# Wide attention with stacked high and low parts, the last feed-forward's first gates alone, and expert numbers read among tiles

### Which function is being tuned?

```python
# layer 1, attention: DIM_HEAD = 64
q = (xn @ w_q).reshape(B, SQ, 16, 64)
k, v = jnp.split(context @ w_kv, 2, axis=-1)      # then heads as for q
scores = jnp.einsum('bqhd,bkhd->bhqk', q * 64 ** -0.5, k)
out = jnp.einsum('bhqk,bkhd->bqhd', jax.nn.softmax(scores, -1), v).reshape(B, SQ, 1024)
x = x + tanh(g_xattn[1]) * ((out @ w_out + b_out) * jnp.tanh(gate[0]))
# layer 2, feed-forward: each token through its own expert
idx = jnp.argmax(x @ Wr + br, -1)
# layer 3, feed-forward
p = softmax(x @ router_w);  best, which = top_k(p, 4);  best = best / best.sum(-1)
y = sum over the four of best * (gelu(x @ up_w[e]) @ down_w[e])
```

### Which lines change?

In the wide attention ScalarE and VectorE write the high and low parts of a pair's K and Q into one tile, and DMA copies them into a stack for each head: K high and Q high on partitions 0 to 63, K high and Q low on 64 to 127, and K low on 0 to 63. One matmul over 128 partitions and one over 64 replace three. Projections run three pairs ahead, the scale goes into Wq, and the clearing of the row table in DRAM moves to the first feed-forward. The 23 expert numbers are read at the start of layer 2's feed-forward (11) and among its tiles (12). Layer 3's feed-forward makes the gates of the first 512 tokens first and those of the others after the second expert's low parts. Four blocks clear old semaphores after their first GpSimd work. The shift rows of layer 3's attention are set once, in layer 2's feed-forward. Cut to its core:

```diff
-                pe.wait_ge(expert_ready, 1)
-                R.own_expert = [pe.value_load(R.ex[0:1, i:i + 1], min_val=0, max_val=E - 1) for i in range(SORTED_TILES)]
...
-                v.tensor_copy(R.ex[:], R.exf[:]).then_inc(expert_ready, 1)
+                chain(v.tensor_copy(R.ex[:], R.exf[:]))
...
+                clear = c.zrow[:, 0:D].unsqueeze(1)
+                for start in range(0, NO_ROW + ZERO_ROWS, B * S):
+                    rows = c.rows[start:min(start + B * S, NO_ROW + ZERO_ROWS), :].rearrange("(p t) d -> p t d", p=P)
+                    sp.dma_start(rows, clear.broadcast_to([P, rows.shape[1], D])).then_inc(c.rows_cleared, 16)
...
+                zeros = QS[3 * DH:3 * DH + 2].rearrange("p r h n -> p (r h) n").bitcast(F32)
+                sp.dma_start(zeros, c.zrow[0:2, :].unsqueeze(1).broadcast_to([2, RING * HU, S])).then_inc(R.rows_set, 16)
...
-                own_expert = R.own_expert
-
+                own_expert = []
+
+                def load_experts(count):
+                    for i in range(len(own_expert), min(len(own_expert) + count, NTL)):
+                        own_expert.append(pe.value_load(R.ex[0:1, i:i + 1], min_val=0, max_val=E - 1))
+
+                load_experts(11)
...
                 turn_rows(0)
+                load_experts(2)
                 for i in range(NTL + 2):
+                    if i in (1, 2):
+                        load_experts(3)
+                    elif 3 <= i < 7:
+                        load_experts(1)
...
-                    if k < NC:
-                        turn_gates(k)
+                    if k == 0:
+                        turn_gates(0)
+                    if 2 <= k <= NC:
+                        turn_gates(k - 1)
...
+                def best_four(T, part):
+                    n = T.stop - T.start
+                    p = pr[:, T, :]
+                    c1, c2 = cmp1[:, 0:n], cmp2[:, 0:n]
+                    theirs = p.rearrange("p t (a e) -> p t a e", a=1).broadcast_to([P, n, E, E])
+                    ours = p.rearrange("p t (e a) -> p t e a", a=1).broadcast_to([P, n, E, E])
+                    per_token = m1[:, T].rearrange("p (t a) -> p t a", a=1).broadcast_to([P, n, E])
+                    if part == 0:
+                        v.tensor_tensor(c1, theirs, ours, ALU.is_gt)
+                        chain(v.tensor_tensor(c2, theirs, ours, ALU.is_equal))
+                    elif part == 1:
+                        chain(v.tensor_tensor(c2.rearrange("p t e f -> p t (e f)"), c2.rearrange("p t e f -> p t (e f)"),
+                                              w["before"].rearrange("p (a n) -> p a n", a=1).broadcast_to([P, n, E * E]),
+                                              ALU.mult))
+                        chain(v.tensor_tensor(c1, c1, c2, ALU.add))
+                    elif part == 2:
+                        chain(v.tensor_reduce(rank[:, T, :], c1, AX.X, ALU.add))
+                        chain(v.tensor_single_scalar(rank[:, T, :], rank[:, T, :], 4.0, ALU.is_lt))
+                        chain(v.tensor_tensor(p, p, rank[:, T, :], ALU.mult))
+                    else:
+                        chain(v.tensor_reduce(m1[:, T], p, AX.X, ALU.add))
+                        chain(v.reciprocal(m1[:, T], m1[:, T]))
+                        chain(v.tensor_tensor(p, p, per_token, ALU.mult))
+                        v.tensor_scalar(gates[:, T, :], p, tgate, None, ALU.mult).then_inc(gates_ready, 1)
...
+
+                for part in range(4):
+                    best_four(slice(0, CH), part)
                 hidden_low(0)
                 for k in range(len(K)):
                     q, e = K[k]
...
+                    if k == 0:
+                        place_gates(0)
...
                         hidden_low(k + 1)
+                    if k == 0:
+                        for part in range(4):
+                            best_four(slice(CH, NT), part)
                     scale(k)
+                    if 1 <= k < NC:
+                        place_gates(k)
...
+                    sp.wait_ge(hi_ready, m + 1)
+                    sp.wait_ge(lo_ready, m + 1)
+                    need(sp, n_ready, 2 * (m - SLOTS + 1))
+                    for s in range(2):
+                        r = slice(W64 * s, W64 * (s + 1))
+                        sp.dma_start(stack[0:W64, m % SLOTS, s, :, :].bitcast(F32),
+                                     parts[r, m % 2, 0:3, :].bitcast(F32)).then_inc(in_slot(m)[0], 16)
+                        sp.dma_start(stack[W64:P, m % SLOTS, s, KH:Q + 1, :].bitcast(F32),
+                                     parts[r, m % 2, 1:4:2, :].bitcast(F32)).then_inc(in_slot(m)[0], 16)
+                    if m >= 2:
+                        for s, dst, src in next_loads[2 * (m - 2):2 * (m - 1)]:
                             sp.dma_start(dst, src).then_inc(s, 16)
...
-                        pe.matmul(o, qh[:, m % 2, s, q], kh[:, m % 2, :], start=True, stop=False)
-                        pe.matmul(o, qh[:, m % 2, s, q], kl[:, m % 2, :], start=False, stop=False)
-                        i = pe.matmul(o, ql[:, m % 2, s, q], kh[:, m % 2, :], start=False, stop=True)
+                        both = stack[:, m % SLOTS, s, :, :]
+                        pe.matmul(o, both[:, Q, q], both[:, KH, :], start=True, stop=False)
+                        i = pe.matmul(o, both[0:W64, Q, q], both[0:W64, KL, :], start=False, stop=True)
...
                 project(0)
+                project(1)
+                project_v(0, 0)
+                project(2)
+                for i in range(1, 4):
+                    project_v(0, i)
...
-                        if s == 0 and m + 1 < M:
-                            project(m + 1)
-                        if m == 0 and s == 0:
-                            for i in range(4):
-                                project_v(0, i)
...
                 def split(m):
                     act.wait_ge(qk_ready, m + 1)
-                    need(act, n_ready, 2 * (m - 1))
-                    for s in range(2):
-                        r = slice(W64 * s, W64 * (s + 1))
-                        act.activation(qh[r, m % 2, s, :], QKB[r, 0:S], ACT.Copy, scale=SC).then_inc(hi_ready, 1)
-                    act.copy(kh[:, m % 2, :], QKB[:, S:2 * S]).then_inc(hi_ready, 1)
+                    if m >= 2:
+                        act.wait_ge(*in_slot(m - 2))
+                    act.copy(parts[:, m % 2, 1:3, :].rearrange("p a n -> p (a n)"), QKB[:, :]).then_inc(hi_ready, 1)
...
                 def split(m):
-                    v.wait_ge(hi_ready, 3 * (m + 1))
-                    for s in range(2):
-                        r = slice(W64 * s, W64 * (s + 1))
-                        v.scalar_tensor_tensor(ql[r, m % 2, s, :], QKB[r, 0:S], SC, qh[r, m % 2, s, :].bitcast(F32),
-                                               ALU.mult, ALU.subtract).then_inc(lo_ready, 1)
-                    v.tensor_tensor(kl[:, m % 2, :], QKB[:, S:2 * S], kh[:, m % 2, :].bitcast(F32),
-                                    ALU.subtract).then_inc(lo_ready, 1)
+                    v.wait_ge(hi_ready, m + 1)
+                    v.tensor_tensor(parts[:, m % 2, 0:4:3, :], QKB[:, :].rearrange("p (a n) -> p a n", a=2),
+                                    parts[:, m % 2, 1:3, :].bitcast(F32), ALU.subtract).then_inc(lo_ready, 1)
```

More of the change, by code:

```diff
@@ L204, in banded_attention @@
     SHIFT_ROW = 3 * DH
-    stack_loads = lambda u: 16 * sum(7 if stacks or n >= RING else 6 for n in range(u % RING, u + 1, RING))
+    stack_loads = lambda u: 16 * sum(7 if n >= RING else 6 for n in range(u % RING, u + 1, RING))
     pre = f"L{L}_"
@@ L271, in stack @@
                                          src).then_inc(stacked[u % RING], 16)
-                    if stacks or u >= RING:
+                    if u >= RING:
                         sp.dma_start(QS[SHIFT_ROW:SHIFT_ROW + 2, r, :, :].bitcast(F32),
@@ L337, in scores @@
                             pe.wait_ge(ones_in, 16)
+                            pe.wait_ge(arrive.rows_set, 16)
                     masked = not masked_by_max(h)
@@ L786, with __init__ @@
     STEPS = 12
-    def __init__(self, sb, place):
+    def __init__(self, sb, place, rows_set):
+        self.rows_set = rows_set
         part = iter(np.cumsum([0, NT * E, NT * E, (NT + 1) * E, P]))
@@ L847, in roped_attention @@
      po_ready, resid, st_ready, mv_ready, rstd_ready, xn_ready, xT_ready, xnT_ready, zeroed, kf_ready, k_turned,
-     v_turned, gated_bias, biased, made, lg_ready, route, rank_ready, w1_high, w1_low, table, expert_ready) = (
+     v_turned, gated_bias, biased, made, lg_ready, route, rank_ready, w1_high, w1_low, table) = (
         sem(n) for n in (
@@ L853, in roped_attention @@
             "ln_xT", "ln_xnT", "zeroed", "k_roped", "k_turned", "v_turned", "gated_bias",
-            "biased", "route_constants", "logits_ready", "route_step", "rank_ready", "next_w1_high", "next_w1_low", "table_step",
-            "expert_ready"))
```

(105 more changed lines are left out.)

4 lines of the change are left out of this document (removed).

### What does the profiler show before the change?

One profiled execution on the slowest core, in us unless ns is written; L12 is line 12 of the kernel. 1 busy time (PEld: TensorE's weight loads), 2 busy tenths in 40 slices (PEclk: granted clock), 3 DMA queues, 4 the chain that ended last, 5 costly groups with the idle time before them and its releaser, 6 DMA issues. The chain is left out here.

```text
span 1517.6 us, 29026 instructions
## 1 busy us (share of the span) xinstructions
PE 1276.3 (84%) x9236; PEld 1043.7 (69%) x9236; DVE 1013.7 (67%) x3165; ACT 784.2 (52%) x1905; POOL 589.1 (39%) x985
## 2 busy tenths in 40 slices
PE   3899878996699999999685888862957899689998
PEld 2677655896588888888583666642946777468887
DVE  5788544355587777778466778752336888577776
ACT  1456543200687777777430545551312556358886
POOL 6477710001344444444354001123235778612222
PEclk9999979898799999999895999985976999789999
DMA  3753020000900000000004652201226642042120
GB/s 70 109 71 57 11 70 1 1 2 11 256 21 5 2 5 5 1 2 2 1 1 59 103 89 43 41 10 28 41 55 107 110 73 30 1 76 65 46 53 14
DMA packets 68198, 66.22 MB, mean 44 GB/s; under 512 B 8769, under 2 KB 55874, under 8 KB 68050
## 3 DMA queue, kind: packets, MB, share of 16 engines
q1 hardware_dynamic: 66290, 60.76, 21.3%
q0 software_dynamic: 1760, 3.61, 1.3%
HBM read 31.36 MB, written 12.58 MB: 29 GB/s over the span
## 5 line engine op out<-in xcount | busy, mean ns | idle before, releaser
L2812 POOL TENSOR_SCALAR L_pn<-L_pn,L_rs 128x256 f32<-128x256 f32 x128 | 138.7, 1084 | 191.1 <-DVE L_rs L2834 188.4
L483 ACT ACTIVATE L_pt<-bank 128x384 f32<-128x384 f32 x256 | 122.4, 492 | 73.8 <-PE bank L353 72.4
L587 POOL TENSOR_SCALAR_AFFINE_SELECT L_pt<-L_pt 128x254 f32<-128x254 f32 x256 | 105.3, 411 | 79.3 <-ACT L_pt L483 77.6
L342 PE MATMUL bank<-L_k_stack,L_q_stack 128*128 128x192 f32 x512 | 124.5, 333 | 8.5 <-DVE L_mx L652 8.5
L2768 ACT ACTIVATE L_pn<-bank,L_nm 128x256 f32<-128x256 f32 x256 | 119.6, 474 | 23.2 <-DVE L_nm L2857 23.2
L2210 DVE TENSOR_TENSOR F_hl<-F_hs,F_hh 128x512 fp32r<-128x512 f32 x128 | 102.2, 824 | 36.0 <-ACT F_hh L2147 35.9
L593 POOL TENSOR_SCALAR_AFFINE_SELECT L_pt<-L_pt 128x254 f32<-128x254 f32 x256 | 105.2, 411 | 0.0
L1257 DVE TENSOR_REDUCE L_mx<-bank 128x2 f32<-128x512 f32 x128 | 85.1, 680 | 29.4 <-PE bank L954 28.8
L353 PE MATMUL bank<-L_q_stack,L_k_stack 128*128 128x192 f32 x512 | 101.0, 283 | 4.2 <-DMA L_q_stack<-L_sh 4.0
L342 PEld LDWEIGHTS bank<-L_k_stack,L_q_stack 128*128 128x128 f32 x512 | 92.5, 211 | 14.0 <-DVE L_mx L652 11.8
L2857 DVE TENSOR_REDUCE L_nm<-bank 128x2 f32<-128x512 f32 x128 | 87.6, 685 | 19.0 <-PE bank L2644 18.0
(11 more groups left out here) (463 smaller groups left out, 3688.0 us busy)
## 6 DMA issues: line engine op xcount, KB each, us to landing
L_q_stack<-L_parts SPq DMA_DIRECT2D x144, 64.0 KB
L_k_stack<-L_parts SPq DMA_DIRECT2D x144, 64.0 KB
expert_rows<-zrow SPq DMA_DIRECT2D x8, 1024.0 KB, 9.8
F_gb<-gate_rows SPq DMA_DIRECT2D x32, 256.0 KB, 4.0
L_ct<-in_ctxT SPq DMA_DIRECT2D x32, 128.0 KB, 4.9
place_middle<-in_F_W SPq DMA_DIRECT2D x16, 256.0 KB, 5.4
place_last<-in_F_W SPq DMA_DIRECT2D x16, 256.0 KB, 4.9
place_first<-in_F_W SPq DMA_DIRECT2D x9, 256.0 KB
```

Source lines behind the costliest of these rows:

```text
L342: m = pe.matmul(NPS[n % 2][:, t * W:(t + 1) * W], QS[:, r, h, t * P:(t + 1) * P], KS[:, r, h, lo[t]:lo[t] + W], start=not masked, stop=Tru ...
L483: act.activation(pt[:, n % PR, :, :], src, ACT.Exp, scale=scale).then_inc(p_ready, 1)
L587: g.affine_select(out=far, in_=far, compare_op=ALU.is_ge, fill=0.0, base=-1, pattern=[[WINDOW, TPB], [-1, P - 1]], channel_multiplier=1).t ...
L2812: g.tensor_scalar(pn[:, n % 4, 0, :], pn[:, n % 4, 0, :], rs[:, n % 4, 0:1], None, ALU.mult).then_inc(norm0_ready, 1)
```

### How long did it take before?

| | before |
|---|---|
| median of 3 runs (lowest to highest) | 1521.91 us (1521.24 to 1523.77) |
| the profiled execution: its time, its span | 1519.31 us, 1517.6 us |
| busy share of the span: TensorE, its weight loads, VectorE, ScalarE, GpSimd | 84%, 69%, 67%, 52%, 39% |
| mean granted TensorE clock, share of full speed | 0.914 |
| score matmuls of the wide attention (line 2642), first to last start | 386.1 to 724.5 us |
| fullest of 40 slices of DMA | 256 GB/s |

### What was predicted before the run?

The prediction took a chain of eight layers, with TensorE limiting the wide attention. Savings of 27, 5, 7, 2 and 3 us summed to 44 us, giving 1478 us, range 1460 to 1502.

### What happened to the run time?

New time over old: 1.027, so slower.

The changed kernel takes 1563.26 us (median of 4 runs, 1561.34 to 1566.60) against 1522.51 us for the kernel before (4 runs). The ratio is 1.027, 95% interval 1.0250 to 1.0291: slower by 41 us, where 44 us less were forecast. The profiled execution of the changed kernel has a span of 1562.1 us, 44.5 us more than that of the kernel before, whose profiled execution (1519.31 us) was 3 us faster than its median.

A forecast was written before the change was run, and what follows sets the result against it.

The forecast's parts named there:

- over stacked 128-row operands: Wide attention scores: four matmuls per head instead of six, 0.12 us apart, saving 31 us of TensorE; 27 us counted.
- The copy of about 650 KB per pair: Wide attention: new DMA copy before the scores, 4.7 us per pair at about 140 GB/s, with over 10 us available.
- ScalarE and VectorE did not become the limit: Wide attention: both lose roughly half a microsecond of work per pair, so neither should become the limit.
- a start with less waiting: Wide attention: 5 us gained from less waiting at its start, beside the 27 us counted for the matmuls.
- The way to the other side: Wide attention: copy so late that scores wait 1 us in every pair, about 1545 us; slower overall given 0.07.
- The expert numbers: Before the third feed-forward: reads moved beside first gathers and among tiles, some 12 us earlier, part given back; 7 us counted.
- The 4 to 5 us that the prediction gave back among the tiles: Third feed-forward: twelve expert-number reads among tiles return 4 to 5 us of the some 12 us gained.
- The gates of the fourth feed-forward: Fourth feed-forward: first gate quarter costs some 6 us less, other three return to VectorE two experts later; 2 us gained.
- The semaphore clears: Semaphore clears moved behind first work: 3 us gained.

### Why was the prediction wrong?

**The main cause.** The change replaces three score matmuls of 128 rows by one of 128 and one of 64, and so alternates the row count from each matmul to the next. Alternating matmuls start 0.31 us apart, where equal ones start 0.12 us apart: each change adds 0.19 us, as much as a weight load, and the load is recorded as starting together with its matmul, no longer ahead of it. Four matmuls of a head take 1.25 us in place of 0.82 us for six; 0.43 us for each of 128 heads is 55 us, nearly all of the 58 us by which the new wide attention is slower than the old one with all else equal. A smaller part is TensorE's clock: the changed kernel ran at 0.50 of full speed until about 421 us, the kernel before until about 401, and 68 matmuls between 400 and 420 us took about 7 us longer than at its own rate with the full clock (an estimate). With the second matmul also over 128 rows (64 of them zeros), and nothing else changed, the kernel took 1463.6 us, 99.6 us less than the changed kernel; with the row counts only grouped, 128, 128, 64, 64, it took 1508.4 us.

The Trainium skill has a rule on this in "TensorEngine Tiling (Array Packing)", section Key Properties: "Changing tiling mode (not just tile) drains the TensorE". The runs agree that a change costs time, and give the price here: 0.19 us for each change. Whether that time is the draining, the load that is no longer hidden, or both, no run separates.

**The step that failed.** The prediction counted four matmuls per head in place of six, all "over stacked 128-row operands", at 0.12 us each: 31 us less. Two of the four read only 64 rows. It took the distance of equal matmuls for a sequence whose sizes differ, and counted instructions; the runs showed 1.25 us for the four, not 0.48. Each row of the trace carries the size of its matmul, and the trace of before already held a case: the first score matmul after the product with V (a change from 128x64 to 128x128) has its load start together with it and is followed 0.23 us later (520.75 and 520.98 us), where the others are 0.12 us apart.

**What was right in the wide attention.** The copy of about 650 KB per pair was put at 140 GB/s; in the steady stage of the kernel with zero rows DMA moved 144 GB/s. It was to land in time, and no score matmul is recorded as waiting for it. ScalarE and VectorE did not become the limit. Pairs were to take about 4.7 us, and with 128 rows throughout they took 4.6 (score matmuls from 391.2 to 684.8 us, 63.5 pairs); counted the same way the changed kernel took 6.2 and the kernel before 5.3 (the prediction read 5.2). The forecast total of 1478 us is thus missed by the changes of row count: without them the kernel ended 14 us below it. There the wide attention gave 41 us (1463.6 us against 1505.0 with the old one put back), where 32 were forecast, 27 for the matmuls and 5 for a start with less waiting. No run splits the 41; the first scores came 11.6 us after the first projection, where it was 4.4 before, so the start gained nothing up to there.

**The way to the other side** that the prediction named, copies that land so late that the scores wait 1 us in every pair, did not occur (it was put at 1545 us; 64 pairs added to 1478 us make 1542). The kernel became slower by another way.

**The expert numbers** were put at 7 us and gave 9. The stage begins 0.3 us after the table's last step, in place of 12.7: 12.4 us earlier. The first rows are turned 9.2 us after the first gather, in place of 6.6 (1045.47 to 1052.10 before): 2.6 us go back, and 0.7 us had been lost in layer 2's attention. The reads are not what took the 2.6 us: the eleventh begins at 1100.9 us, 2.8 us before that turn. The turn waited for the fourth gather, which landed 5.2 us after its issue at 1098.47 us; before, it took 2.6. Just ahead of it, at 1098.20 us, the changed kernel issues a new copy, the 80 KB of zeros for the shift rows. In the three further kernels that were run with that copy (the score matmuls grouped, zero rows, the old wide attention) the fourth gather took 5.0 to 5.3 us. That the copy holds the gather up is argued; no run leaves it out. The 4 to 5 us that the prediction gave back among the tiles did not show: first to last product take 59.0 us, 59.1 before.

**The gates of the fourth feed-forward** were put at 2 us, and the stage gave 7.7. Counted from the first router product, the first low parts come 15.4 us in, before 22.0: 6.6 us earlier. The other three quarters take 6.4 us (1382.15 to 1388.53 us), where all four took 10.3 us before (1320.0 to 1330.3 us), and the third expert's low parts still start 30.2 us in, before 33.2. Over the stage, from the first router product to the last down product, TensorE sat idle for 6.0 us in place of 11.2; the other 2.5 of the 7.7 us are busy time. The clock has a part in that: in the 11 us after the first low parts began it was 0.74 before (1330.3 to 1341.5 us), and 1.00 in the 15 us after they began in the changed kernel (1375.5 to 1390.3 us). How much each part is worth was not tested.

**The semaphore clears**, 3 us in the forecast, do not show clearly. At the first projection of the wide attention the kernel is 1.3 us ahead of before, but 1.5 us ahead already at the last projection of layer 0's attention (133.2 against 134.7 us), where nothing was moved.

### What carries over to other kernels?

Read the sizes in a run of matmuls, not only their number: here a matmul with fewer rows saved nothing by them, and cost 0.19 us more at each change of size. Pad with zeros to one size, or group equal sizes, before counting what fewer instructions bring. Where a stage loses although an engine has less to do, look at the distance between starts in a timeline of some microseconds first: it names the cause before any total does.

### What did the runs show of the hardware that was not expected?

A change between 128 and 64 rows costs 0.19 us in either direction for matmuls of 256 columns of fp32r, at the full granted clock: alternating matmuls start 0.31 us apart in place of 0.12. At half the clock it cost 0.30 us (0.51 in place of 0.21, around 398 us of the changed kernel). The 64 added rows of zeros cost nothing: with equal sizes grouped, two matmuls of 64 rows and two of 128 rows took 0.43 us each pair.

A VectorE step on 256 elements took 0.72 us at the start of layer 3's feed-forward, and one at 1372.39 us took 1.40, while the same steps on 768 elements took 0.94 to 0.96 us some 12 us later. In the trace of before, GpSimd's casts of 512 elements took 1.60 us beside such steps and 0.61 us after them. That the two engines slow each other there was not tested.
